# Attention with a mixture of experts: the order of the last two batches' work at the end of the kernel

### Which function is being tuned?

```python
xn = _layernorm(x, axis=-1)
x = x + _L0_attn_ref(xn, W1, b1, Wp, bp) + _L0_ffn_ref(xn, gate_w, expert_gate, expert_up, expert_down, shared_gate, shared_up, shared_down)

# _L0_attn_ref: causal attention, 16 heads of 8, then
return a @ Wp + bp

# _L0_ffn_ref
shared = _ffn(xf, shared_gate, shared_up, shared_down)   # _ffn: silu(x @ gw.T) * (x @ uw.T) @ dw.T
topw, topi = jax.lax.top_k(softmax(xf @ gate_w.T), 2)
topw = topw / (topw.sum(-1, keepdims=True) + 1e-20)
# routed: for each expert, _ffn of its tokens times their weight, summed
return (shared + routed).reshape(B, S, H)
```

### Which lines change?

TensorE turns batch 6 to tokens inside batch 7's down products, between the projection and the low parts, and no longer behind them. ScalarE evicts batch 6 ahead of the last high part of batch 7, and no longer behind it. VectorE multiplies batch 7's gates ahead of batch 6's additions of the residual and the expert rows, and no longer behind them. Nothing else differs, and the work is the same.

```diff
--- before.py
+++ after.py
@@ -1272,6 +1272,8 @@
                     pe.matmul(res_bank[:], sdn_lo[r, c, :], s_hid_hi[par][r, c, :], start=False, stop=False)
                 pe.wait_ge(a_ld[par], 16 * (half(t, par, 0) + 1))
                 pe.matmul(res_bank[:], wout[:], a_in[par][:], start=False, stop=False)
+                if isinstance(n, int) and n == B - 1:
+                    back_to_tokens(B - 2, 0)
                 for c, r in enumerate(rows):
                     if isinstance(n, int) and n == B - 1 and c == FC - 1:
                         pe.wait_ge(last_low, 1)
@@ -1308,7 +1310,6 @@
                     back_to_tokens(*shift(("r", i), par, -2))
                     shared_down(*shift(("r", i), par, -1))
             shared_down(B - 1, 1)
-            back_to_tokens(B - 2, 0)
             back_to_tokens(B - 1, 1)
 
         @block.scalar
@@ -1572,6 +1573,8 @@
                 for c in range(1, FC):
                     shared_sigmoid(n, c)
                     hidden_high(n, par, c - 1)
+                if isinstance(n, int) and n == B - 1:
+                    result_out(B - 2, 0)
                 hidden_high(n, par, FC - 1)
 
             def result_out(t, par):
@@ -1604,7 +1607,6 @@
             weigh_last()
             weigh_second(B - 2)
             shared_step(B - 1, 1)
-            result_out(B - 2, 0)
             result_out(B - 1, 1)
 
         @block.vector
@@ -1957,8 +1959,8 @@
                 if n >= 2:
                     add_rest(n - 2, n % 2)
             add_last_choices()
+            shared_hidden(B - 1, 1)
             add_choices(B - 2)
-            shared_hidden(B - 1, 1)
             last_low_part()
             add_rest(B - 3, 1)
             add_rest(B - 2, 0)
```

### Where does the old version spend its time?

The page is one execution under the profiler, slowest core; times in us unless marked ns, Lnnn a source line. Parts: engine busy times, 40 slices in busy tenths (PEclk is TensorE's granted clock), DMA queues, the critical chain, the costliest instruction groups (busy, mean ns, idle before and its releaser), DMA issues.

```text
span 487.4 us, 13500 instructions
## 1 busy us (share of the span) xinstructions
PE 475.2 (97%) x4523; PEld 325.1 (67%) x4524; DVE 373.6 (77%) x688; ACT 353.3 (72%) x769; POOL 334.9 (69%) x424
## 2 busy tenths in 40 slices
PE   8999999999999999999999999999999999999995
PEld 3455554554544545455543599999999999877772
DVE  7998789999999998999992376666666666367875
ACT  2578888788878888888887676666666666467672
POOL 6677735534689888898888548777787876674632
PEclk9999999999999999999999999999999999999999
DMA  6557433311212655422111222222222224183742
GB/s 195 179 151 221 180 135 127 113 67 52 105 40 96 213 181 194 130 95 100 62 41 62 61 68 79 72 70 81 70 70 76 65 70 146 44 237 111 213 148 68
DMA packets 55900, 54.68 MB, mean 112 GB/s; under 512 B 8432, under 2 KB 42576, under 8 KB 55600
## 3 DMA queue, kind: packets, MB, share of 16 engines
q1 hardware_dynamic: 50736, 44.12, 29.2%
q0 software_dynamic: 4544, 9.35, 5.8%
q10 hardware_dynamic: 576, 0.62, 0.4%
HBM read 20.77 MB, written 18.68 MB: 81 GB/s over the span
## 4 chain that ended last, share of the span: by engine, by line
PE 76%; POOL 9%; ACT 5%; DVE 4%; issue 3%; DMA 2%; SPq 1%; DVEq 0%; POOLq 0%; ACTq 0%
PE av_bank L1000 13%; PE st_banks L973 12%; PE av_bank L1203 11%; POOL sorted_x L711 4%; PE mx_pair L1188 4%; PE mx_pair L1190 4%; PE mx_pair L1189 4%; ACT probs L1410 3%; PE st_banks L870 2%; PE st_banks L1188 2%; PE st_banks L1190 2%; PE st_banks L1189 2%; PE st_banks L1171 2%; DVE neg_max L1749 2%; PE av_bank L1015 2%
## 5 line engine op out<-in xcount | busy, mean ns | idle before, releaser
L1749 DVE TENSOR_REDUCE neg_max<-mx_pair 128x2 fp32r<-128x256 f32 (+3 forms) x256 | 200.8, 817 | 20.6 <-PE mx_pair L957 15.2
L1410 ACT ACTIVATE probs<-st_banks 128x512 f32<-128x512 f32 (+1 forms) x384 | 178.1, 531 | 39.1 <-PE st_banks L973 37.6
L973 PE MATMUL st_banks<-q_st,k_st 32*128 32x384 f32 (+3 forms) x512 | 112.4, 392 | 3.3 <-DVE neg_max L1749 0.5
L973 PEld LDWEIGHTS st_banks<-q_st,k_st 32*128 32x128 f32 x512 | 57.8, 182 | 76.5 <-ACT probs L1410 56.1
L814 POOL DMA_INDIRECT y_tok<-y_sb,y_rows x78 | 77.5, 994 | 44.1 <-issue 31.1
L1000 PE MATMUL av_bank<-probs,v_wide 128*18 128x128 f32 (+2 forms) x1272 | 93.7, 385 | 0.0
L947 PE MATMUL mx_pair<-k_st,q_st 31*128 31x256 f32 (+3 forms) x512 | 88.7, 383 | 0.6 <-DVE neg_max L1749 0.5
L711 POOL DMA_INDIRECT sorted_x<-xn_rows,slot_idx x64 | 63.0, 984 | 13.5 <-issue 12.9
L1203 PE MATMUL av_bank<-edn,hidT 128*128 (+1 forms) x468 | 58.6, 275 | 0.0
L1203 PEld LDWEIGHTS av_bank<-edn,hidT 128*128 128x128 f32 (+1 forms) x468 | 55.3, 191 | 0.3 <-issue 0.2
L670 POOL TENSOR_SCALAR_AFFINE_SELECT probs<-probs 128x1024 f32<-128x1024 f32 x32 | 35.3, 1103 | 28.1 <-ACT probs L1410 27.9
(11 more groups left out here) (230 smaller groups left out, 894.1 us busy)
## 6 DMA issues: line engine op xcount, KB each, us to landing
sorted_x<-zeros SPq DMA_DIRECT2D x13, 387.0 KB, 3.3
xg<-sorted_x SPq DMA_DIRECT2D x39, 129.0 KB, 2.2
q_st<-q_hi SPq DMA_DIRECT2D x14, 256.0 KB
k_st<-k_hi SPq DMA_DIRECT2D x14, 256.0 KB
picked<-y_tok SPq DMA_DIRECT2D x14, 256.0 KB, 3.9
egu<-in_e_gu SPq DMA_DIRECT2D x2, 1408.0 KB, 7.1
x_all<-in_x SPq DMA_DIRECT2D x8, 256.0 KB, 3.6
q_st<-m_sq SPq DMA_DIRECT2D x128, 2.0 KB
```

Source lines behind the costliest of these rows:

```text
L973: ins = pe.matmul(st_banks[:, i % 3, lo:lo + w], k_st[buf][32 * j:32 * j + 32, g, kb * P:(kb + 1) * P], q_st[buf][32 * j:32 * j + 32, g, k ...
L1410: act.activation(dst, src, ACT.Exp, scale=SCALE).then_inc(st_free, 1)
L1749: ins = dve.tensor_reduce(neg_max[:, g, 0, h:h + 2, qb], mx_pair[i % 2][:, :, lo:lo + (qb + 1) * P], AX.X, ALU.max, negate=True)
```

### How fast was the old version?

| | |
|---|---|
| median of 3 runs | 490.8 us (490.74 to 492.34) |
| the profiled execution | 489.14 us, its span 487.4 us |
| PE (TensorE matmul) | 475.2 us busy, 97% of the span |
| DVE (VectorE) | 373.6 us, 77% |
| ACT (ScalarE) | 353.3 us, 72% |
| POOL (GpSimd) | 334.9 us, 69% |

### Faster or slower?

About level: a run takes 0.48% less time than it did.

With the change the kernel takes 488.29 us (median of 7 runs, 488.02 to 489.17) against 490.74 us before (7 runs, 489.43 to 492.34): 2.45 us less, a ratio of 0.9952 with a 95% interval of 0.9935 to 0.997. The profiled execution took 488.30 us with a span of 486.6 us. Busy times hardly move: PE 475.0 us, DVE 374.0, ACT 353.5, POOL 334.1.

The account below looks back on a forecast made before the run. The prediction took the kernel's end to be bound by a chain passing between engines, not TensorE alone. Earlier high copy 1.95 us less transposes 0.55 us gave 1.4 us off 490.8: 489.4 us, range 488.4 to 490.7.

Parts of the forecast that it names:

- The shift of the last high copy: At the end on ScalarE: batch 7's last high copy starts at about 477.4 instead of 479.34, 1.95 us earlier.
- The four transposes: Batch 6's transposes on TensorE now stand ahead of batch 7's low products: 0.60 us at most, 0.55 us subtracted.
- The last low part: On VectorE behind 1.85 us of additions: begins near 478.6, ends in time for TensorE at about 480.3.
- the forecast rival: Additions and last low part stretch near GpSimd's low parts; TensorE waits longer than it gained: 491.3 us, no separate chance.
- the subtraction from 490.8 us: Whole kernel: net gain of 1.95 - 0.55, or 1.4 us, taken off 490.8 us, giving 489.4 us.

### Why the prediction had most of the mechanism and missed the time

**The main cause.** VectorE multiplies batch 7's gates before it makes batch 6's additions. Until then it waited 0.75 us for a store and added for 1.85 us before it gave TensorE what it needed, and TensorE idled 1.48 us. What follows is measured by the end stretch, from VectorE's last addition of expert rows for batch 7 to its final addition. With VectorE's order changed alone the kernel took 487.94 us against 490.65, and the end stretch fell from 10.39 to 8.80 us; with the whole change it is 8.78 us. With TensorE's and ScalarE's moves alone the kernel took 492.81 us against 490.65, and at a mean granted clock of 1.000 490.51 (4 runs) against 489.96 (29 runs): they cost something by themselves and earn nothing.

**The shift of the last high copy**, ScalarE's copy of the high part of batch 7's last chunk, was forecast as 1.95 us. Reckoned from the last addition for batch 7, it started 479.34 - 473.46 = 5.88 us in before and 478.17 - 474.33 = 3.84 us in after: 2.04 us. That step held, with the bound that it named: ScalarE's eviction of batch 6 cannot begin until batch 6's down products are done, and the copy stands behind it.

**The four transposes** of batch 6 were put at 0.55 us on the path. They took 0.44 us there. Net 2.04 - 0.44 = 1.60 us, and the traces show 1.61 where 1.4 had been forecast.

**The last low part** was expected to begin 1.85 us after VectorE's products and to end in time. The size of that step missed, and only the transposes ahead of it kept the miss off the path: the additions began at 477.40 and the low part only at 480.33, 2.93 us later, and TensorE's weight load still waited 0.17 us for it. The four additions of the residual took 2.22 us in place of 1.14 while GpSimd worked (476.36 to 478.94). With VectorE's order changed alone, where the transposes do not stand in between, TensorE waited 0.81 us for this low part. That is the forecast rival, additions stretched beside GpSimd, at its real size: it ate what the earlier high copy would have given, and no more. The Trainium skill, "SBUF — State Buffer", section "Who interferes with whom", says that a VectorE instruction with two SBUF inputs contends with a GpSimd instruction that reads SBUF. The traces agree: the products with an operand in PSUM took 0.68 us with or without GpSimd at work, while the same last low part, with both operands in SBUF, took 1.26 us beside GpSimd before the change and 0.68 us without it after. No run took GpSimd's work away, so that it is what stretched the additions rests on this comparison.

**The step that failed is the subtraction from 490.8 us: the clock was a term of the sum put at nothing, without a reason.** The forecast took 1.4 us off the median as if the clock would fall as often as before. The traced execution had taken 489.14 us, at a mean granted clock of 1.000; the median stands among executions of which 45 in 74 had a clock of 0.997 or less. Sorted by clock, executions of before at 0.998 or more take 489.96 us (29 runs) and of after 488.07 us (13 runs). Between these the change brings 1.89 us. The other 0.56 us of the 2.45 measured goes with the clock falling more rarely: in 6 of 19 executions in place of 45 of 74. So the forecast time of 489.4 us was 1.1 us too high: 0.2 us of that is the end stretch, sized at 1.4 for 1.6, 0.56 us is the clock, and 0.28 us no trace accounts for; the last 0.06 us is between 490.8 and 490.74, the two medians of the kernel before. The range, down to 488.4, just missed 488.29, and it was not one lucky timing: the changed kernel taken again gave 488.21 us (12 runs).

**What stays open.** Why the clock fell more rarely. Three of five traces of the kernel before had a clock of 0.993, and in all three it fell at 256 to 268 us, far ahead of the change; a trace of the changed kernel at 0.995 has its fall at 236 to 244 us. Such executions, below 0.997, are about as frequent in both kernels (29 of 74 and 6 of 19). What the changed kernel lacks are the executions at 0.997: 16 of 74 before (490.85 us), none in 19 after. They were never traced. That they are falls in the end, behind TensorE's idle time, is a guess with some support: with the idle time lengthened from 1.48 to 2.33 us no execution of 12 stayed above 0.997, and the traced one stood at 1.2 GHz in most of 482 to 486 and lost 1.35 us. But filling the idle time with transposes gave 489.97 against 490.85 us, ratio 0.9996 with an interval of 0.9979 to 1.0012, and two of its 12 executions still had 0.997. So it is not shown that the change removes those falls. The 0.28 us between 1.89 and the 1.61 of the traces is also left. It is less than the spread of like executions (488.98 to 490.47 us), and less than the 0.44 us between the like executions of two kernels with the same end stretch (489.97 before, 489.53 with the idle time filled).

### What carries over to other kernels?

When an in-order engine feeds another, put the product that the other waits for ahead of work that has slack, above all ahead of work that itself waits for a store; here that one swap was the whole gain. Moves that pair with it should be priced alone: taking the transposes and the eviction earlier looked like help, but without the swap it made the kernel slower and with it changed nothing. And before a forecast is subtracted from a median, ask whether the traced execution is one of the median's kind, and what the change may do to how often the others occur: 1.7 us lay between the two here, more than the forecast itself.

### What did the runs show of the hardware?

The granted clock of TensorE falls now and then in the midst of dense attention work on one core. In one execution of the kernel before it was 0.84 of full over 256 to 260 us, with TensorE busy for 3.46 of 4 us after 3.98 in the 4 us from 252, and 0.50 over 260 to 264, with TensorE busy for 4.00 of 4 us. Such an execution took 491.93 us, 2.0 us more than the median of those at full clock.

It also falls in the end of the kernel, after idle time. Where TensorE had idled 2.33 us ahead of 479.74 and worked with gaps since, the clock was 0.58 and 0.57 of full over 482 to 484 and 484 to 486, and a group of three matmuls that takes 1.26 us at full clock took 2.27. The Trainium skill, "TensorE: Matmul & The Clock Gate", section "What's actually happening", says that the half rate is the default state and that activity releases it. The trace with the lengthened idle time fits that; the falls at 260 us, with TensorE busy, do not look like it, and no run here tells their cause.

A fall behind TensorE's last work costs nothing but still lowers the mean: the changed kernel's trace at 0.999 has its clock at 0.71 over 485 to 486 and 0.50 over 486 to 487, with the last matmul done at 483.01.

Four additions on VectorE (128x128, operands in SBUF) took 1.14 us alone and 2.22 us beside GpSimd's subtraction, while products with one operand in PSUM kept their 0.68 us. It is not always VectorE that pays: in the trace of the kernel before, four such additions that began at 436.69 took 1.13 us, and GpSimd's two subtractions that began at 436.70 took 3.52 us, against 2.53 for the two from 478.18.
